# Layers two and three kept in PSUM, a bias laid in by matmul, and a new order of the groups

**Profile.** One profiled execution on the slowest core, in us unless ns is written; L12 is line 12 of the kernel. 1 busy time (PEld: TensorE's weight loads), 2 busy tenths in 40 slices (PEclk: granted clock), 3 DMA queues, 4 the chain that ended last, 5 costly groups with the idle time before them and its releaser, 6 DMA issues.

```text
span 315.5 us, 5684 instructions; the slowest of 8 cores (312.2 to 315.5 us)
## 1 busy us (share of the span) xinstructions
PE 269.6 (85%) x2076; PEld 179.6 (57%) x2076; DVE 242.2 (77%) x590; ACT 163.8 (52%) x332; POOL 152.6 (48%) x204
## 2 busy tenths in 40 slices
PE   0277999999999999999979979784888997899980
PEld 0145777777776779997655445332435474466430
DVE  0797898998999733968865578998789658767984
ACT  1645767767766685914724374434632445322263
POOL 2355678787776794327943776712050122100521
PEclk9997999999999999999987999997799999999996
DMA  6986455355462412017000000000000000000033
GB/s 147 339 250 270 137 183 219 133 194 209 133 166 102 135 29 108 2 19 252 0 1 2 0 3 0 0 2 0 1 1 2 0 2 0 0 2 0 2 130 137
DMA packets 7580, 26.13 MB, mean 83 GB/s; under 512 B 896, under 2 KB 1024, under 8 KB 5632
## 3 DMA queue, kind: packets, MB, share of 16 engines
q1 hardware_dynamic: 7552, 25.76, 24.6%
HBM read 23.66 MB, written 2.10 MB: 82 GB/s over the span
## 4 chain that ended last, share of the span: by engine, by line
PE 50%; DVE 33%; ACT 9%; issue 3%; DMA 2%; POOL 1%; DVEq 0%; ACTq 0%
PE bank L513 10%; PE bank L505 7%; PE bank L515 6%; PE bank L518 6%; PE bank L492 5%; DVE ss L1296 5%; PE bank L493 5%; PE bank L494 5%; PE bank L516 4%; DVE arena L1778 3%; DVE stats L1713 3%; DVE arena L1325 2%; DMA h_sb<-x_turned 2%; DVE t_sb L1694 1%; ACT t_sb L915 1%
## 5 line engine op out<-in xcount | busy, mean ns | idle before, releaser
L513 PE MATMUL bank<-arena 128*128 128x512 f16 (+3 forms) x256 | 70.9, 303 | 4.3 <-DVE arena L1325 4.3
L505 PE MATMUL bank<-ident,y_f 128*128 128x128 f32 x256 | 40.9, 287 | 14.6 <-POOL y_f L2059 14.6
L515 PE MATMUL bank<-arena 128*128 128x384 f16 (+1 forms) x192 | 53.0, 276 | 0.0
L518 PE MATMUL bank<-arena 128*128 128x384 f16 (+1 forms) x192 | 52.8, 275 | 0.0
L926 ACT ACTIVATE arena<-bank 128x512 f16<-128x512 f32 x64 | 37.9, 593 | 26.6 <-PE bank L505 26.5
L1296 DVE TENSOR_REDUCE ss<-t_sb 128x8 f32<-128x1024 f32 x32 | 38.8, 1213 | 14.3 <-ACT t_sb L915 14.3
L516 PE MATMUL bank<-arena 128*128 128x128 f16 x256 | 49.7, 220 | 0.0
L1325 DVE TENSOR_TENSOR arena<-bank,arena 128x512 f16<-128x512 f32 x64 | 42.4, 681 | 5.9 <-ACT arena L926 5.9
L505 PEld LDWEIGHTS bank<-ident,y_f 128*128 128x128 f32 x256 | 31.7, 149 | 15.7 <-issue 12.8
L492 PE MATMUL bank<-arena 128*128 128x512 f16 (+1 forms) x100 | 31.9, 335 | 5.1 <-DVE t_sb L1689 2.0
L516 PEld LDWEIGHTS bank<-arena 128*128 128x128 f16 x256 | 25.2, 99 | 13.0 <-issue 0.9
(11 more groups left out here) (285 smaller groups left out, 678.6 us busy)
## 6 DMA issues: line engine op xcount, KB each, us to landing
o_sb<-x_turned SPq DMA_DIRECT2D x3, 1024.0 KB, 7.4
t<-x_turned SPq DMA_DIRECT2D x3, 1024.0 KB, 6.3
wg_both<-x_turned SPq DMA_DIRECT2D x3, 1024.0 KB, 5.5
wl_both<-x_turned SPq DMA_DIRECT2D x3, 1024.0 KB, 5.6
h_sb<-x_turned SPq DMA_DIRECT2D x3, 1024.0 KB, 5.5
arena<-x_own SPq DMA_DIRECT2D x2, 1024.0 KB, 8.5
h_sb<-x_turned SPq DMA_DIRECT2D x2, 512.0 KB, 7.5
o_sb<-L_gnn_W_grav SPq DMA_DIRECT2D x1, 1024.0 KB, 5.9
```

The costliest lines, as they stand in the source:

```text
L505: last = eng.transpose(XT_BANK[n % len(XT_BANK)][:, c], xn_f[:, b, c], ident[:, :])
L513: last = eng.matmul(S_BANK[t][:, r], hi[:, c], hi[:, r], start=first, stop=False)
L515: eng.matmul(S_BANK[t][:, off], hi[:, c], lo[:, off], start=False, stop=False)
L518: last = eng.matmul(S_BANK[t][:, off], lo[:, c], hi[:, off], start=False, stop=False)
```

**Starting point.**

| | before |
|---|---|
| median of 3 runs | 316.46 us (315.77 to 317.12) |
| the profiled execution's own time | 317.24 us |
| its span, slowest core (all: 312.2 to 315.5) | 315.5 us |
| busy PE, DVE, ACT, POOL | 269.6, 242.2, 163.8, 152.6 us |
| chain that ended last | PE 50%, DVE 33%, ACT 9%, issue 3%, DMA 2%, POOL 1% |
| granted TensorE clock, mean of the core | 0.964 |

**Reference program.**

```python
def layer0(x, weight, bias):               # weight = adj (128x128), x is (64, 128, 512)
    xn = transpose(x, (2, 0, 1))           # 512 nodes
    x_norm = xn / norm(xn, axis=-1)
    mean_sim = einsum('nbl,mbl->nm', x_norm, x_norm) / B
    A = mean_sim where it is among the 153 largest of its row (without itself), else 0
    An = dinv[:, None] * A * dinv[None, :]
    return transpose(einsum('sd,sbl->dbl', An, einsum('nbl,lo->nbo', xn, weight)) + bias)
def layer12(x, bias):                      # support = kernel = adj
    return einsum('bnf,nm->bmf', x, adj * adj) + bias          # bias over the 512 features
def layer3(h):
    z_l, z_g, v = h @ W_lang.T, h @ W_grav.T, h @ W_V.T
    K = sigmoid-gated sum of row-stochastic causal kernels of z_l (cosines) and z_g (distances)
    return (K @ v) @ W_O.T
x = layernorm(x + layer0(x, adj, bias0))
x = layernorm(x + layer12(x, bias1))
x = layernorm(x + layer12(x, bias2))
x = layernorm(x + layer3(x))
```

**Change tried.**

- In stages B and C TensorE first writes the bias row into the bank, as a product of a constant 128x128 matrix with the bias in fp16 parts (high part on partitions 0 to 63, low part on 64 to 127), and the mixing products add to it. Each bias row is centred once (its mean subtracted). The sum is not copied to SBUF.
- The statistics of all stages come from a ScalarE Square with accumulation, about the mean; the mean is zero in B and C, and is accumulated by VectorE's own sum in A and K. bn_stats is gone. fp16 high and low parts of stage B, and h after stage C, are read from PSUM.
- The semaphores are split by group. Stages A, B and C of group 0 stand ahead of group 1's on every engine. The four rows' xw are in separate banks, and the first of them stand before the end of the search.
- The product of the pair W_V, W_O stands after the weight products of group 0 in layer three, in place of before stage A; all four u products of group 0 stand behind it.

```diff
@@ TensorE @@
+            def lay_bias(layer, g):
+                eng.wait_ge(bias_done, layer)
+                for b in ROWS:
...
+                    eng.matmul(MIX("ABC"[layer], g, b)[:, :], bias_each[:, layer - 1, :], bias_cut[:, layer - 1, :],
+                               start=True, stop=False)
...
-                         t_hi[g][:, b, :], t_lo[g][:, b, :], start=True, stop=True).then_inc(pe_mix, 1)
+                         t_hi[g][:, b, :], t_lo[g][:, b, :], start=False, stop=True).then_inc(pe_mix[g], 1)
...
+            product(1, 0, triangle=True)
+            xw(0, 0)
+            product(1, 1, triangle=True)
+            xw(0, 1)
+            product(1, 2, triangle=True)
+            product(1, 3, triangle=True)
             count_found()
-            product(2, 0, triangle=False, some=range(2))
-            xw(0, 0)
-            degrees()
-            product(2, 0, triangle=False, some=range(2, T))
-            xw(0, 1)
-            product(2, 1, triangle=False, some=range(2))
-            spread_degrees()
-            product(2, 1, triangle=False, some=range(2, T))
-            product(2, 2, triangle=False)
-            spread_first((0, 1))
             xw(0, 2)
             xw(0, 3)
+            degrees()
+            xw(1, 0)
+            spread_degrees()
+            xw(1, 1)
+            spread_first((0, 1))
             spread(0, 2)
-            xw(1, 0)
             spread(0, 3)
-            xw(1, 1)
             xw(1, 2)
+            lay_bias(1, 0)
             spread(1, 0)
+            shift(0)
+            for b in ROWS:
+                mix(1, 0, b)
             xw(1, 3)
             spread(1, 1)
-            mix(1, 0, 0)
...
+            lay_bias(2, 0)
             for b in ROWS:
                 mix(2, 0, b)
-            product(2, 3, triangle=False)
+            spread(1, 2)
+            spread(1, 3, range(2))
             turn_h(0, 0)
             turn_h(0, 1)
+            spread(1, 3, range(2, T))
...
+            yt(LANG, 0, 3)
+            product(2, 0, triangle=False)
             turn_half_distances(0)
             grams(LANG, 0)
             turn_h(1, 0)
             turn_h(1, 1)
+            turn_gram(0)
+            product(2, 1, triangle=False)
             turn_h(1, 2)
             turn_h(1, 3)
+            product(2, 2, triangle=False)
+            product(2, 3, triangle=False)
+            spread_norm_column(0)
+            for b in ROWS:
+                u_product(0, b)
@@ ScalarE @@
+            def deviations(stage, g, b):
...
+                eng.activation(x_in[g][:, b, :], src, ACT.Square, bias=centre,
+                               accum_out=dev_sum[:, g, n, b:b + 1]).then_inc(dev_done[g], 1)
-                    normalised(h_two[g][:, b, :], g, 2, b).then_inc(h_act, 1)
+                    eng.activation(h_two[g][:, b, :], MIX("C", g, b)[:, :], ACT.Copy,
+                                   scale=rstd[:, g, 2, b:b + 1]).then_inc(h_act[g], 1)
@@ VectorE @@
-                    eng.scalar_tensor_tensor(out=t_sb[g][:, b, :], in0=MIX(stage, g, b)[:, :],
-                                             scalar=shifted[:, s, b:b + 1], in1=(bias1_row, bias2_row)[layer - 1][:, :],
-                                             op0=ALU.add, op1=ALU.add).then_inc(mix_used, 1)
-                eng.bn_stats(stats[:, g, layer, b, :], t_sb[g][:, b, :]).then_inc(stat_done, 1)
+            def second_high(g, b):
+                eng.wait_ge(dev_done[g], row_at("B", b) + 1)
+                eng.tensor_scalar(t_hi[g][:, b, :], MIX("B", g, b)[:, :], shifted[:, g, b:b + 1], None,
+                                  ALU.add).then_inc(thi_dve[g], 1)
+            def second_low(g, b):
+                t_high_done(eng, "B", g, b)
+                eng.scalar_tensor_tensor(out=t_lo[g][:, b, :], in0=MIX("B", g, b)[:, :], scalar=shifted[:, g, b:b + 1],
+                                         in1=t_hi[g][:, b, :], op0=ALU.add, op1=ALU.subtract).then_inc(tlo_dve[g], 1)
-                    eng.tensor_tensor(ws_f[:, half, :], bcast_mid(w1_of[layer][:, :], G // 2),
-                                      bcast_last(rstd[:, g, layer, half], P), ALU.mult).then_inc(wf_done, 1)
-                    eng.tensor_tensor(ws_lo[:, g, half, :], ws_f[:, half, :], ws_hi[:, g, half, :],
-                                      ALU.subtract).then_inc(wlo_done, 1)
+                    eng.scalar_tensor_tensor(out=ws_lo[:, g, b, :], in0=w1_of[layer - 1][:, :],
+                                             scalar=rstd[:, g, layer - 1, b:b + 1], in1=ws_hi[:, g, b, :],
+                                             op0=ALU.mult, op1=ALU.subtract).then_inc(wlo_done[g], 1)
+            def h_rows(g):
+                for b in (1, 3):
+                    eng.tensor_scalar(h_two[g][:, b, :], MIX("C", g, b)[:, :], rstd[:, g, 2, b:b + 1], None,
+                                      ALU.mult).then_inc(h_dve[g], 1)
```

More of the change, by code:

```diff
@@ L287, in gnn_kernel @@
         xwlo_done = sem("xwlo_done")
-        pe_mix = sem("pe_mix")
-        mix_used = sem("mix_used")
-        stat_done = sem("stat_done")
+        each_group = lambda name: [sem(f"{name}{g}") for g in range(NG)]
+        pe_mix = each_group("pe_mix")
+        t_added = each_group("t_added")
+        mean_done = each_group("mean_done")
+        dev_done = each_group("dev_done")
         dve_link = sem("dve_link")
         act_link = sem("act_link")
[L293 to L301, removed]
+        var_ready = each_group("var_ready")
+        r0_ready = each_group("r0_ready")
+        norm_ready = each_group("norm_ready")
+        thi_act = each_group("thi_act")
+        thi_dve = each_group("thi_dve")
+        thi_pool = each_group("thi_pool")
+        tlo_dve = each_group("tlo_dve")
+        tlo_pool = each_group("tlo_pool")
+        whi_done = each_group("whi_done")
+        wlo_done = each_group("wlo_done")
         shift_ready = sem("shift_ready")
@@ L395, in gnn_kernel @@
[L395 to L406, removed]
@@ L409, in gnn_kernel @@
-        WIDE_ORDER = ([("G", 0, j) for j in range(T)] + [("U", 0, 0)] + [("L", 0, j) for j in range(T)]
-                      + [("U", 0, b) for b in range(1, G)]
+        STAGES = "ABCK"
+        row_at = lambda stage, b: STAGES.index(stage) * G + b
+        MIX = lambda stage, g, b: MIX_BANK[stage, g][b]
+        added_at = lambda stage, b: "AK".index(stage) * G + b
+        R_ORDER = ["ln0", "ln1", "ln2", "lang", "ln3", "ln3 end"]
+        r_at = R_ORDER.index
+        SPLIT_ORDER = [(stage, b) for stage in "AB" for b in ROWS]
@@ new lines, in gnn_kernel @@
+        HIGH_ON_ACT = {0: [("A", 0), ("A", 1), ("A", 2), ("B", 3)], 1: [("B", 3)]}
+        HIGH_ON_POOL = {0: [], 1: [("A", 0), ("A", 1), ("A", 2)]}
+        LOW_ON_POOL = {0: [("A", 0), ("A", 1), ("A", 2)], 1: [("A", 0), ("A", 1), ("A", 2)]}
+        HIGH_ON_DVE = {g: [row for row in SPLIT_ORDER if row not in HIGH_ON_ACT[g] + HIGH_ON_POOL[g]] for g in range(NG)}
+        LOW_ON_DVE = {g: [row for row in SPLIT_ORDER if row not in LOW_ON_POOL[g]] for g in range(NG)}
+        WIDE_ORDER = ([("G", 0, j) for j in range(T)] + [("L", 0, j) for j in range(T)]
+                      + [("M", 0, d) for d in range(T)] + [("U", 0, b) for b in ROWS]
@@ L427, in tiles, with t_parts, t_high_done, h_made @@
             return ap.rearrange("p (t m) -> p t m", t=T)
+        def t_parts(eng, stage, g, b):
+            row = (stage, b)
+            t_high_done(eng, stage, g, b)
+            for signal, rows in ((tlo_pool, LOW_ON_POOL), (tlo_dve, LOW_ON_DVE)):
+                if row in rows[g]:
+                    eng.wait_ge(signal[g], rows[g].index(row) + 1)
+        def t_high_done(eng, stage, g, b):
+            row = (stage, b)
+            for signal, rows in ((thi_act, HIGH_ON_ACT), (thi_pool, HIGH_ON_POOL), (thi_dve, HIGH_ON_DVE)):
+                if row in rows[g]:
+                    eng.wait_ge(signal[g], rows[g].index(row) + 1)
+        def h_made(eng, g, b):
+            eng.wait_ge((h_act, h_dve)[b % 2][g], b // 2 + 1)
         block = ctx.enter_context(nc.Block())
@@ L592, in product @@
                 eng.wait_ge(w_lo, T * (b + 1))
-                if PB <= n <= 2 * T:
-                    eng.wait_ge(prod_used, n - PB + 1)
-                dst = PROD_BANK[n % PB] if n < 2 * T else M_BANK[d]
+                if k == 2:
+                    if 0 in some:
+                        wide_free(wide_at("M", 0, d))
+                    dst = WIDE("M", 0, d)
+                else:
+                    if n >= PB:
+                        eng.wait_ge(prod_used, n - PB + 1)
+                    dst = PROD_BANK[n % PB]
                 c, r = slice(d * P, (d + 1) * P), slice(d * P if triangle else 0, N)
@@ L600, in product @@
                 if T - 1 in some:
-                    last.then_inc(prod_done, 1)
+                    last.then_inc(prod_done if k < 2 else pe_wide, 1)
             def degrees():
@@ L653, in spread_first, with spread @@
```

(222 more changed lines are left out.)

557 lines of the change are left out of this document (245 added, 312 removed).

**Estimate beforehand.** From 160 us on, TensorE sets the pace while layer chains, supplied by VectorE, decide when work is ready. Half of 24 us, 12, less 3.4 for bias products is 8.6, rounded to 8: 316.5 - 8 = 308.5 us, range 302 to 316.

**Effect.** New time over old: 1.0261, so slower.

| | before | after |
|---|---|---|
| median | 316.12 us (315.71 to 317.12, 4 runs) | 324.86 us (324.23 to 325.23, 4 runs) |
| ratio to before | | 1.0261, 95% interval 1.0239 to 1.0284 |
| the profiled execution's own time, span | 317.24, 315.5 us | 324.5, 322.5 us |
| busy PE, DVE, ACT, POOL | 269.6, 242.2, 163.8, 152.6 us | 274.0, 225.6, 178.0, 144.5 us |

The kernel became slower by 2.6% (8.7 us between the medians, 8.3 us by the ratio), though VectorE was relieved of 16.6 us of work. In some executions of these kernels the cores of one die, or some pairs of cores, run at a lower granted clock for much of the time (0.81 and 354.87 us in one case, where the same kernel otherwise takes about 314 us), and every median and ratio here is of the other executions.

The account below looks back on a forecast made before the run.

Parts of the forecast that it names:

- VectorE supplied TensorE too slowly in the layers: 200 to 220 us: VectorE, the supplier, busy 18.9 of 20 us, TensorE 14.3; the change takes some 30 us from VectorE.
- about 24 us of idle time and low clock could be won, and half of it would come back: TensorE, 160 to 300 us: 17.1 us idle plus 3.4, 2.2 and 1.2 us of clock; half expected back, 12 us.
- group 0's h would be there well before 218.6 us: Group 0 no longer queues behind group 1, so the transposes of its h start well before 218.6 us.
- 16 bias products cost 3.4 us: TensorE pays 16 added 128x512 products, each 0.21 to 0.22 us after the last: 3.4 us, taken off the 12 won.
- ScalarE could hold the squares: ScalarE, busy 55.7 of 140 us in 160 to 300, can hold some 25 us more; each square 0.91 us.
- The strongest way to lose: Squares queue in order with ScalarE's evictions, TensorE waits more in late stages; nothing won, bias products paid: 320 us.
- The other half of that sentence: The late stages, where TensorE would wait more, have work that grew by the moved product; part of the 320 us case.

**Why the prediction was wrong.**

**The main cause of the outcome.** The change orders group 0 ahead of group 1 on every engine, and two PSUM evictions of VectorE were left behind chains that they had nothing to do with. TensorE, working its list in order, stood 7.5 us for the low part of xw(1, 2) (x times adj for row 2 of group 1), which waited behind group 0's mixing layers, and 3.7 us for the low part of the last tile of the W_V, W_O product, which waited behind the scaling of group 0's language kernel. With those two instructions moved forward, and all else of the change kept, the kernel took 313.9 us, ratio 0.9896 to before; with the first alone 318.3 us, with the second alone 319.4 us, and without either 324.9 us. The two places cost 11.0 us by the medians and 11.5 by the ratios; all the rest of the change together won about 3 us (ratio 0.9896), and which part of it won them was not separated.

**That VectorE supplied TensorE too slowly in the layers** was right. In 200 to 220 us VectorE went from 18.9 to 10.5 of 20 us, and TensorE from 14.3 to 18.2. The longest wait of TensorE before, 4.0 us, names GpSimd's rows of h, but these had waited 6.8 us for VectorE's statistics.

**That about 24 us of idle time and low clock could be won, and half of it would come back**, is the step that failed. I took an idle share to be a supply problem that less VectorE work solves, and didn't follow each in-order list to the instruction on which TensorE's next product would wait. From 160 us to the start of the last chain (the transposes of group 1's language gram), idle time and the clock's loss together went from 22.8 us up to 26.8, so instead of 12 us won, 4.0 were lost, and TensorE's work grew by 2.9. With both instructions moved they came to 16.1: even then 6.7 us back, not 12. The 24 us themselves were a little high: the shares of clock were charged on whole windows, idle time too (6.8 us), where the loss summed over half microseconds of busy time is 6.0 us.

**That group 0's h would be there well before 218.6 us** was right: its transposes began at 209.9 us, and at 203.6 with both instructions moved. It was worth little, because 15 us of TensorE's work had moved behind it (62.8 us before, 77.9 with both instructions moved), 10.3 us of it the product of W_V and W_O by the distance of its 48 matmuls. Of the 15.0 us by which h came earlier, 11.8 were given back there, and the 25.0 us of the last chain stayed. Whether the shorter layers or the new order of the groups brought h forward was not separated.

**That 16 bias products cost 3.4 us** was about right as TensorE's work: in that stretch it rose by 2.9 us, and by 3.6 with the two moves. As a cost in time, which is how the sum used it, it is not borne out: with each of them done twice, work rose by another 2.9 us in the mean of the cores, but the last chain began only 1.0 us later, and the two executions took 324.75 and 325.79 us for 324.86. What they cost when they are there once was not measured.

**That ScalarE could hold the squares** was right: they took 686 to 718 ns each with a bias and 597 ns straight from PSUM without one, 24.1 us in 160 to 300 us with their accumulator reads, where 25 were forecast, and the longest wait of TensorE there that names ScalarE was 1.2 us. The strongest way to lose that I named was its queue, giving 320 us. The queue that lost was VectorE's, the one that the change had relieved. The other half of that sentence, that late stages grow by the moved product, is borne out in part: leaving out three quarters of the matmuls of the W_V, W_O product won 1.7 us in the kernel before and about 4.3 us in the changed one, the latter from one execution.

**The range, 302 to 316 us,** had no place for a misplaced instruction; the loss by queueing, 320 us, lay outside it.

**What to carry to other kernels.**

When a change reorders in-order lists, go through the consumer's list and ask for each instruction which producer frees its buffer, and what stands ahead of that producer in its own list; a short eviction (0.7 us here) behind a dependent chain of 8 us costs the chain. A new buffer-sharing pair, such as two products on one bank, needs this look most. An engine with less work doesn't deliver sooner if the piece that is asked for stands at the wrong place. A single long wait in the list of waits is worth following first: here each of two was cut by moving one instruction. And when a result is brought forward, ask what work was moved behind it to do so: here 15 us, for 15 us earlier.

**What the runs showed of the hardware that was not expected.**

- A wait can cost more than its length, by the clock behind it. Behind the 7.5 us wait the granted clock was at its lower level of 1.2 GHz (0.50 in 199.0 to 199.5 us): matmuls of 128x512 started 0.43 us apart until 201.2 us, in place of 0.22. The same stood behind the 3.7 us wait. Moving an instruction that had caused a 3.7 us wait (1.0 us was left) won 4.7 us on top of the first move and 5.6 us alone; on top of the first move 2.4 us of that was idle time and 2.5 us the clock's loss, mean of eight cores. For the 7.5 us wait it was not so: moving its instruction won 6.9 us, with 2.3 us of new waiting elsewhere.
- Extra TensorE work was largely absorbed: 16 matmuls more were 2.9 us of work and put the start of the last chain back by 1.0 us, as idle time fell by 0.6 us and the clock's loss by 1.3 (means of eight cores, one profiled execution each).
- The clock differed between the cores of one execution: the twelve matmuls of the last u product took 4.4 us on two cores of the changed kernel and 2.8 us on the other six. So a difference at one point of two traces should be looked at on all cores.
- Square with an accumulator took ScalarE 597 ns from PSUM without a bias, 686 ns from PSUM with one and 711 ns from SBUF with one, plus 0.19 us for reading the accumulator; VectorE's read of its accumulator took 0.08 us.
